# Keys written twice by ScalarE from PSUM, TensorE's groups written out, a new order of the steps

### What does this kernel compute?

```python
def _L1_xattn_ref(hidden_states, audio_kv, mask, Wq, Wk, Wv, Wo, ln_gamma, ln_beta, gate):
    a = _layer_norm(audio_kv, ln_gamma, ln_beta)
    Q = (hidden_states @ Wq.T)   # 16 heads of 16
    K = (a @ Wk.T)
    V = (a @ Wv.T)
    scores = jnp.einsum('bhtd,bhsd->bhts', Q, K) * HEAD_DIM ** -0.5
    attn = jax.nn.softmax(jnp.where(mask, scores, -jnp.inf), axis=-1)
    out = jnp.einsum('bhts,bhsd->bhtd', attn, V)
    return hidden_states + jnp.tanh(gate) * (out @ Wo.T)
...
x = _L0_xattn_ref(x, ctx_2048, ...)      # attention over channels, instance norm
x = _L1_xattn_ref(x, ctx_2048, mask, ...)
x = _L2_xattn_ref(x, ctx_2048, mask, ...)
x = _L3_xattn_ref(x, ctx_2048, ...)
```

### Which lines change?

ScalarE evicts K1 and K2 with two activations, one for each slot, straight into `kbd`; scale and bias carry the 0/1 column. GpSimd's `spread_keys` and the tile `k_tmp` go. VectorE makes `own_row` in the prologue, and ScalarE makes `own_bias` there. TensorE's loop over the groups becomes a Python loop, so its instructions for all 8 groups stand one behind the other; the other engines keep their loops. The lists `group_order` and `prologue_order` have new orders.

```diff
-    o += H(0) + L(0) + p("K2", 0) + p("Q1", 0) + nxt(("ST", 0)) + nxt(("ST", 1)) + p("V1", 0) + S(1, 0) + S(1, 1)
-    o += copied("V1", 0) + H(1) + L(1) + X(1, 0) + S(1, 2) + S(1, 3) + nxt(("ST", 2)) + p("V1", 1) + nxt(("ST", 3)) + X(1, 1)
-    o += p("K3", 0) + p("Q1", 1) + p("K2", 1) + X(1, 2) + X(1, 3) + nxt(("MV", 0)) + T(1, 0) + S(1, 4) + S(1, 5) + S(1, 6)
...
-    o += T(0, 5) + A(0, 2) + A(0, 3) + f("K1", 0) + f("K1", 1) + T(0, 6) + T(0, 7) + A(0, 4) + nxt(("E", "K1", 1)) + A(0, 5)
-    o += A(0, 6) + A(0, 7)
+    o += H(0) + p("V1", 0) + L(0) + p("K2", 0) + p("Q1", 0) + p("K2", 1) + nxt(("ST", 0)) + H(1) + nxt(("ST", 1))
+    o += p("K3", 0) + L(1) + S(1, 0) + S(1, 1) + S(1, 2) + S(1, 3) + X(1, 0) + X(1, 1) + p("Q1", 1) + p("V1", 1)
...
+    o += T(3, 1) + A(0, 4) + A(0, 5) + A(0, 6) + A(0, 7) + f("K1", 1) + p("PV", 1) + copied("PV", 1)
...
-        k_tmp = sb("k_tmp", [P, NK, TOK])
+        own_bias = sb("own_bias", [P, 2, 2, NK])
...
+                    if l == 2 and i == 0:
+                        used += [("P", "K2", 0), ("P", "K2", 1)]
...
-                    if i == 0:
-                        pe.wait_ge(k_spread, 4 * g + (2 + 2 * l))
+                    if l == 1 and i == 0:
+                        pe.wait_ge(keys_ready, g + 1)
...
-            with nc.Fori(0, NG - 1, engines=[pe.engine], hint_back_edge=True) as g:
+            for g in range(NG - 1):
                 iteration(g, False)
             iteration(NG - 1, True)
...
-                    act.wait_ge(k_spread, 2 * l - 1 + i + (ahead(g, 4) if l == 1 else 4 * g))
-                    act.activation(k_tmp[:, i, :], o[:], ACT.Identity, bias=k_bias[:, l - 1, i:i + 1]).then_inc(free, 1)
+                    for h in range(2):
+                        ins = act.activation(kbd[l - 1][:, i, :, h, :], o[:].rearrange("p (b s) -> p b s", s=C), ACT.Identity,
+                                             scale=own_row[:, h:h + 1], bias=own_bias[:, l - 1, h, i:i + 1])
+                    ins.then_inc(free, 1)
+                    if l == 1 and i:
+                        bk, n = fill(g, step, last)
+                        act.wait_ge(free, released(bk, n))
+                        act.sem_inc(keys_ready, 1)
...
-            def spread_keys(g, l, last):
-
-                for i in range(NK):
-                    bk, n = fill(g, ("P", f"K{l}", i), last)
-                    pool.wait_ge(freed[bk], released(bk, n))
-                    each = [P, GB, 2, C]
-                    pool.tensor_tensor(kbd[l - 1][:, i], k_tmp[:, i, :].rearrange("p (b s) -> p b s", s=C).unsqueeze(2).broadcast_to(each),
-                                       own_row[:].unsqueeze(1).unsqueeze(3).broadcast_to(each), ALU.mult).then_inc(k_spread, 1)
```

More of the change, by code:

```diff
@@ L83, in group_order @@
     o = [("SC", 0)]
-    o += H(0) + L(0) + p("K2", 0) + p("Q1", 0) + nxt(("ST", 0)) + nxt(("ST", 1)) + p("V1", 0) + S(1, 0) + S(1, 1)
-    o += copied("V1", 0) + H(1) + L(1) + X(1, 0) + S(1, 2) + S(1, 3) + nxt(("ST", 2)) + p("V1", 1) + nxt(("ST", 3)) + X(1, 1)
-    o += p("K3", 0) + p("Q1", 1) + p("K2", 1) + X(1, 2) + X(1, 3) + nxt(("MV", 0)) + T(1, 0) + S(1, 4) + S(1, 5) + S(1, 6)
-    o += S(1, 7) + X(1, 4) + T(1, 1) + X(1, 5) + X(1, 6) + p("V2", 0) + A(1, 0) + A(1, 1) + T(1, 2) + X(1, 7) + p("K3", 1)
@@ L88, in group_order @@
[L88 to L97, removed]
@@ L98, in group_order @@
-    o += T(0, 5) + A(0, 2) + A(0, 3) + f("K1", 0) + f("K1", 1) + T(0, 6) + T(0, 7) + A(0, 4) + nxt(("E", "K1", 1)) + A(0, 5)
-    o += A(0, 6) + A(0, 7)
+    o += H(0) + p("V1", 0) + L(0) + p("K2", 0) + p("Q1", 0) + p("K2", 1) + nxt(("ST", 0)) + H(1) + nxt(("ST", 1))
+    o += p("K3", 0) + L(1) + S(1, 0) + S(1, 1) + S(1, 2) + S(1, 3) + X(1, 0) + X(1, 1) + p("Q1", 1) + p("V1", 1)
+    o += copied("Q1", 1) + copied("V1", 1) + X(1, 2) + X(1, 3) + T(1, 0) + S(1, 4) + S(1, 5) + S(1, 6) + S(1, 7) + X(1, 4)
@@ new lines, in group_order @@
+    o += p("V3", 0) + X(1, 5) + T(1, 1) + copied("V3", 0) + nxt(("ST", 2)) + A(1, 0) + X(1, 6) + T(1, 2) + A(1, 1) + X(1, 7)
+    o += p("K3", 1) + p("AT1", 0) + A(1, 2) + T(1, 3) + p("O1", 0) + nxt(("ST", 3)) + A(1, 3) + copied("K3", 1) + H(2)
+    o += nxt(("MV", 0)) + p("V2", 0) + L(2) + p("AT1", 1) + f("V0", 0) + p("Q2", 0) + copied("V2", 0) + p("O1", 1) + H(3)
+    o += nxt(("E", "V0", 0)) + p("V3", 1) + copied("V3", 1) + L(3) + S(2, 0) + S(2, 1) + X(2, 0) + S(2, 2) + S(2, 3)
+    o += f("cT", 0) + p("Q2", 1) + X(2, 1) + f("xT", 0) + X(2, 2) + p("V2", 1) + X(2, 3) + S(2, 4) + S(2, 5) + T(2, 0)
@@ new lines, in group_order @@
+    o += X(2, 4) + X(2, 5) + S(2, 6) + S(2, 7) + f("Mn", 0) + f("Mn", 1) + T(2, 1) + X(2, 6) + A(2, 0) + nxt(("E", "Mn", 1))
+    o += X(2, 7) + T(2, 2) + A(2, 1) + f("Mm", 0) + f("Mm", 1) + T(2, 3) + f("cT", 1) + nxt(("E", "Mm", 1))
+    o += nxt(("E", "cT", 1)) + p("AT2", 0) + f("xT", 1) + f("V0", 1) + A(2, 2) + A(2, 3) + nxt(("E", "xT", 1)) + p("O2", 0)
+    o += f("nT", 0) + f("nT", 1) + p("AT2", 1) + S(3, 0) + p("XN", 0) + S(0, 0) + S(0, 1) + S(0, 2) + S(0, 3) + p("O2", 1)
+    o += f("K1", 0) + X(3, 0) + X(0, 0) + X(0, 1) + X(0, 2) + X(0, 3) + nxt(("E", "K1", 0)) + S(3, 1) + T(3, 0) + p("XN", 1)
@@ L100, in group_order @@
+    o += T(0, 0) + T(0, 1) + T(0, 2) + T(0, 3) + S(0, 4) + S(0, 5) + S(0, 6) + S(0, 7) + A(0, 0) + X(0, 4) + A(0, 1)
+    o += A(0, 2) + X(0, 5) + X(3, 1) + X(0, 6) + A(0, 3) + X(0, 7) + T(0, 4) + T(0, 5) + p("PV", 0) + T(0, 6) + T(0, 7)
+    o += T(3, 1) + A(0, 4) + A(0, 5) + A(0, 6) + A(0, 7) + f("K1", 1) + p("PV", 1) + copied("PV", 1)
     return o
@@ L117, in f @@
         return [("P", name, i)]
[L119 to L128, removed]
+    o = p("MT", "MS", "GT") + [("ST", 0)] + [("ST", 1)] + [("ST", 2)] + [("ST", 3)] + [("MV", 0)] + f("xT", 0) + [("NB", 0)]
+    o += f("xT", 1) + [("WB", 0)] + f("cT", 0) + f("cT", 1) + p("W0T") + [("NM", 1)] + p("Wq1") + [("NM", 0)] + p("Wk1")
+    o += [("TG", 0)] + p("Wv1", "Wo1", "Wq2") + f("nT", 0) + f("nT", 1) + p("Wk2", "W0", "Wo3T") + f("Mn", 0) + f("Mn", 1)
+    o += [("KB", 1)] + f("Mm", 0) + p("Wv2") + f("Mm", 1) + f("V0", 0) + p("VB1", "Wo2", "VW3") + [("KB", 2)] + [("S", 0, 0)]
+    o += [("S", 0, 1)] + [("OB", 1)] + [("X", 0, 0)] + p("M3") + [("X", 0, 1)] + f("K1", 0) + [("S", 0, 2)] + [("S", 0, 3)]
+    o += [("X", 0, 2)] + [("X", 0, 3)] + [("T", 0, 0)] + [("T", 0, 1)] + f("K1", 1) + f("V0", 1) + p("VB2") + [("T", 0, 2)]
+    o += [("T", 0, 3)] + [("S", 0, 4)] + [("S", 0, 5)] + [("A", 0, 0)] + [("S", 0, 6)] + [("S", 0, 7)] + [("A", 0, 1)]
+    o += [("X", 0, 4)] + [("X", 0, 5)] + [("A", 0, 2)] + [("X", 0, 6)] + [("X", 0, 7)] + [("T", 0, 4)] + [("T", 0, 5)]
+    o += [("A", 0, 3)] + [("T", 0, 6)] + [("T", 0, 7)] + [("A", 0, 4)] + [("A", 0, 5)] + [("OB", 2)] + [("A", 0, 6)]
+    o += [("A", 0, 7)]
     return o
@@ L306, in build @@
         norm_bias_ready, x_normed = sem("norm_bias_ready"), sem("x_normed")
-        m_hi, ctx_hi, k_spread, kv_ready = sem("m_hi"), sem("ctx_hi"), sem("k_spread"), sem("kv_ready")
+        m_hi, ctx_hi, kv_ready = sem("m_hi"), sem("ctx_hi"), sem("kv_ready")
+        own_ready, own_bias_ready, keys_ready = sem("own_ready"), sem("own_bias_ready"), sem("keys_ready")
         bias_step, o_product_ready = sem("bias_step"), sem("o_product_ready")
@@ L864, in bias_columns @@
                 act.wait_ge(bias_step, 2 * l - 1)
+                act.wait_ge(own_ready, 1)
+                for h in range(2):
+                    ins = act.activation(own_bias[:, l - 1, h, :], k_bias[:, l - 1, :], ACT.Copy, scale=own_row[:, h:h + 1])
+                ins.then_inc(own_bias_ready, 1)
+                act.wait_ge(own_bias_ready, l)
                 act.activation(v_bias_wide[:, l - 1], v_bias[:, l - 1, :].unsqueeze(2).broadcast_to([P, NK, P]), ACT.Copy).then_inc(bias_step, 1)
@@ L1060, in weight_step @@
                     dve.tensor_copy(mask_col[:], o[:, 0:B // 2]).then_inc(free, 1)
+                    dve.wait_ge(const_loaded, 16)
+                    dve.tensor_tensor(own_row[:], own_slot[:, 0:2], own_slot[:, 2:4], ALU.add).then_inc(own_ready, 1)
                 elif name == "GT":
@@ L1242, in _ @@
                                    ALU.mult).then_inc(o_product_ready, 1)
[L1243 to L1246, removed]
             with pool.Fori(0, NG - 1) as g:
@@ L1249, in _ @@
                 normalise(g)
-                spread_keys(g, 2, False)
-                spread_keys(g, 1, False)
-            spread_keys(NG - 1, 2, True)
 _WEIGHTS = ['L0_xattn_Wn', 'L0_xattn_bn', 'L0_xattn_Wm', 'L0_xattn_bm', 'L0_xattn_Wl', 'L0_xattn_bl', 'L0_xattn_Wo',
```

### What does the profiler show before the change?

One profiled execution on the slowest core, in us unless ns is written; L12 is line 12 of the kernel. 1 busy time (PEld: TensorE's weight loads), 2 busy tenths in 40 slices (PEclk: granted clock), 3 DMA queues, 4 the chain that ended last, 5 costly groups with the idle time before them and its releaser, 6 DMA issues.

```text
span 718.4 us, 21571 instructions
## 1 busy us (share of the span) xinstructions
PE 647.9 (90%) x8643; PEld 586.5 (82%) x8643; DVE 507.0 (71%) x1083; ACT 464.9 (65%) x893; POOL 202.1 (28%) x169
## 2 busy tenths in 40 slices
PE   2889899899998999989998999979899799999986
PEld 2878898798987888878897888969898688988885
DVE  5767689476883878757786568957688376884575
ACT  2897586484864856757656567557486384766772
POOL 6361600534005520048002380043500544003100
PEclk9899999899999999999999999999999899999999
DMA  6320001100020000200002000020002000000000
GB/s 161 110 64 2 2 2 53 43 2 2 2 92 3 2 1 2 93 3 2 2 2 93 2 2 2 4 92 2 2 2 79 16 2 2 2 31 2 3 2 30
DMA packets 18491, 18.18 MB, mean 25 GB/s; under 512 B 1828, under 2 KB 18340, under 8 KB 18404
## 3 DMA queue, kind: packets, MB, share of 16 engines
q1 hardware_dynamic: 17504, 16.42, 7.0%
q0 software_dynamic: 320, 0.26, 0.4%
q10 hardware_dynamic: 580, 0.14, 0.1%
HBM read 12.63 MB, written 4.19 MB: 23 GB/s over the span
## 4 chain that ended last, share of the span: by engine, by line
PE 52%; DVE 19%; ACT 18%; issue 10%; DMA 1%; DVEq 0%; POOL 0%; ACTq 0%; POOLq 0%
PE psum L381 10%; PE psum L383 8%; PE psum L382 8%; PE psum L592 6%; PE psum L668 4%; ACT work L785 4%; PE psum L612 4%; DVE negmax L972 4%; PE psum L661 3%; DVE state_lo L913 3%; ACT work L778 3%; ACT work L798 3%; DVE shifted L976 3%; ACT v L734 2%; ACT work L746 1%
## 5 line engine op out<-in xcount | busy, mean ns | idle before, releaser
L1170 POOL TENSOR_TENSOR kbd<-k_tmp,own_row 128x1024 f32<-128x1024 f32 x32 | 60.3, 1893 | 355.1 <-ACT k_tmp L729 355.1
L972 DVE TENSOR_REDUCE negmax<-psum 128x8 f32<-128x512 f32 x128 | 87.5, 683 | 52.7 <-PE psum L592 51.8
L785 ACT ACTIVATE work<-shifted 128x512 f32<-128x512 f32 x128 | 79.1, 631 | 28.2 <-DVE shifted L976 26.5
L976 DVE TENSOR_TENSOR shifted<-psum,negmax 128x512 f32<-128x512 f32 x128 | 88.5, 692 | 9.5 <-ACT work L785 4.5
L798 ACT ACTIVATE work<-psum,group_mask 128x512 f32<-128x512 f32 x128 | 79.9, 685 | 0.4
L612 PEld LDWEIGHTS psum<-const,work 64*128 64x128 f32 x1536 | 57.6, 139 | 23.3 <-issue 22.6
L612 PE MATMUL psum<-const,work 64*128 64x64 f32 x1536 | 66.7, 226 | 10.3 <-ACT work L785 6.0
L668 PEld LDWEIGHTS psum<-v,work 128*64 128x64 f32 x2048 | 63.3, 138 | 7.9 <-issue 5.3
L668 PE MATMUL psum<-v,work 128*64 128x34 f32 x2048 | 67.7, 225 | 1.1 <-ACT work L798 1.0
L592 PE MATMUL psum<-kbd,work 64*128 64x128 f32 x1024 | 67.2, 278 | 1.2
L592 PEld LDWEIGHTS psum<-kbd,work 64*128 64x128 f32 x1024 | 60.5, 188 | 5.1 <-issue 3.9
(11 more groups left out here) (186 smaller groups left out, 1752.9 us busy)
## 6 DMA issues: line engine op xcount, KB each, us to landing
x_raw<-in_x_dram SPq DMA_DIRECT2D x8, 512.0 KB, 3.6
c_raw<-in_ctx_dram SPq DMA_DIRECT2D x8, 512.0 KB, 4.5
out_dram<-attn SPq DMA_DIRECT2D x16, 256.0 KB, 4.0
mrow_u<-in_mask_dram SPq DMA_DIRECT2D x8, 64.0 KB, 4.3
kbd<-in_L_xattn_Wq_dram SPq DMA_DIRECT2D x2, 256.0 KB, 3.8
kbd<-in_L_xattn_Wk_dram SPq DMA_DIRECT2D x2, 256.0 KB, 4.2
kbd<-in_L_xattn_Wv_dram SPq DMA_DIRECT2D x2, 256.0 KB, 4.6
kbd<-in_L_xattn_Wo_dram SPq DMA_DIRECT2D x2, 256.0 KB, 5.7
```

The lines of the kernel that those rows point to most:

```text
L785: act.activation(e, shifted[:, i % 2, :].rearrange("t (c k) -> t c k", c=NK), ACT.Exp).then_inc(exps, 1)
L972: dve.tensor_reduce(negmax[:, i % 2, :], sv, AX_X, ALU.max, negate=True).then_inc(rowmax, 1)
L976: dve.tensor_tensor(shifted[:, i % 2, :].rearrange("t (j k) -> t j k", k=C), sv, negmax[:, i % 2, :].unsqueeze(2).broadcast_to([P, NJ, C]) ...
L1170: pool.tensor_tensor(kbd[l - 1][:, i], k_tmp[:, i, :].rearrange("p (b s) -> p b s", s=C).unsqueeze(2).broadcast_to(each), own_row[:].unsqu ...
```

### How fast was the old version?

| what | value |
|---|---|
| time, median of 3 runs | 717.98 us (715.17 to 719.41) |
| time of the profiled execution | 720.23 us |
| its span in the profile | 718.4 us |
| TensorE (PE) busy | 647.9 us (90%) |
| VectorE (DVE) busy | 507.0 us (71%) |
| ScalarE (ACT) busy | 464.9 us (65%) |
| GpSimd (POOL) busy | 202.1 us (28%) |
| mean granted TensorE clock | 0.973 |
| chain that ended last | PE 52%, DVE 19%, ACT 18%, issue 10% |

### What was predicted before the run?

TensorE was taken to bound the kernel, busy 76.65 of 79.80 us an iteration. Removing back-edge holes (19.4 us) and slow clock (8 us) gave 718 - 27 = 691 us, new order and new short waits cancelling; range 681 to 704 us.

### Did it help?

The edit saved 5.3% of the run time.

The changed kernel took 678.61 us (median of 4 runs, 678.14 to 680.43) against 717.26 us before: a ratio of 0.9466 with a 95% interval of 0.9431 to 0.95, or 39 us less. The profiled span fell from 718.4 to 676.7 us.

The account below looks back on a forecast made before the run.

Parts of the forecast that it names:

- 4 of new waits: With the holes gone the other engines have less slack, so 4 us were let come back as short waits.
- Writing TensorE's groups out removes the back edges: 27 us, nearly all on the path: At TensorE's six loop back edges: 19.4 us of waits plus about 8 us of slow clock behind them go.
- 8 us were estimated: Behind TensorE's six back edges: work at about half clock loses 1.4 us at a mean edge, about 8 us.
- The keys matter less, GpSimd's work is off the path: Key eviction: GpSimd loses 60.3 us off the path; ScalarE gains 22.3 us, under 3 us per iteration, in idle time.
- The new order may take 4 us; those two cancel: V1 ahead of Q1 at the boundary takes some 4 of TensorE's 12.0 us state wait, cancelling 4 us of short waits.
- The other side: Hole moves to instruction fetch, ScalarE's 22.3 us lands partly on the path, say 10 us: 728 us; slower by over 0.5%: 0.04.

### Why was the prediction wrong?

The prediction was 691 us, in a range of 681 to 704 us; the kernel took 678.6 us. Direction and bottleneck were right; the gain was 39 us and not 27. The step that failed is the one that gave the new order of the steps 4 us and cancelled them: it was worth 15 to 17 us.

**What the 39 us are.** The main cause is that TensorE stopped standing idle: its idle time fell by 33 us (70.5 to 37.1). The six waits at its loop's back edge, for nothing that the profile shows, went (the holes, 19.4 us), and so did its waits for the split of the state into a high and a low part (12.0 us); its waits for ScalarE's exponentials at the transposes fell from 10.2 to 1.9 us. All other waits together grew by some 6 us. Its busy time fell by 8 us (647.9 to 639.6), as it no longer falls to half clock behind a wait at the edge. The parts of the change, added one after the other in this order, took off in us:

| added | predicted | measured, from ratios of times | measured, from profiled spans |
|---|---|---|---|
| TensorE's loop written out | 23 (27, less 4 of new waits) | 16 | 21 |
| keys written by ScalarE | 0 | 5 | 6 |
| new orders | 4 | 17 | 15 |

**"Writing TensorE's groups out removes the back edges: 27 us, nearly all on the path."** The gross sum was right: the holes went, and busy time fell by 10.7 us with the loop alone written out, where 8 us were estimated. The net was lower: in the old order that gained 16 us by the times. Other waits grew by 9.4 us, 7.2 us of them for the split of the state, which the hole had hidden at the iteration's edge. The prediction let 4 us come back.

The unrolling is not the only cure of the holes. Everything but the unrolling took 676.1 us, no slower than the whole change. The new order ends an iteration on ten long matmuls, which run while the sequencer sits in its branch of 2.7 us. With these moved ahead of three of the last four weighted sums the looped kernel took 694.5 us, with the holes back, and the unrolled one 679.0 us. The prediction had the holes bound to the loop alone.

**"The keys matter less, GpSimd's work is off the path."** This step failed too, by a smaller size. In each iteration GpSimd's two multiplications of 1.89 us ran into the subtraction on VectorE that makes the state's low part. It took 3.20 us instead of 0.69 us, and TensorE waited 1.5 us for it. With the keys written by ScalarE, on top of the unrolling, the kernel went from 699.4 to 693.5 us, although ScalarE had 24.5 us more to do. That the collision is the cause of these 6 us is read from the trace and not shown by a run: with GpSimd's multiplications put back on unused data the kernel took 694.9 us, but that subtraction then took at most 0.95 us, so the collision was not there to be priced. That the keys are also ready sooner stands untested beside it.

**"The new order may take 4 us; those two cancel."** This is the step that failed most. With unrolling and keys in place the new orders took off 15 us (693.5 to 678.6; 17 by the ratios). TensorE's idle time fell by as much, from 52.4 to 37.1 us, at nearly the same busy time (639.0 and 639.6): the wait for the state's split went from 8.5 us to nothing that the profile lists, that of the transposes for one kind of ScalarE's exponentials from 8.0 to 0.6 us. The prediction weighed the order by one wait alone, gave it a third of that wait, and cancelled it against new short waits.

**The other side**, that the hole moves to where instructions are fetched and the kernel takes 728 us, fell: in the written-out kernels no wait of TensorE for nothing is longer than 1.0 us.

**Left open:** how the 15 us divide among the single moves of the order. Looped and unrolled with the new order (676.1 and 678.6 us) are not told apart: their ratios, 0.9456 and 0.9466, lie under 1 us from each other.

### What carries over to other kernels?

A hole at a loop's back edge has two cures: write the loop out, or end its body on a few instructions with much work each, so that the engine has a backlog while its sequencer branches. Before pricing a hole's removal, look at which other waits begin right behind it: here such waits took back up to half. Price a new order by every wait that it moves, and not by one. The work of an engine that is mostly idle can be on the path by what it blocks: compare the longest with the median duration of the same instruction on its neighbour (here 3.2 and 0.69 us).

### What did the runs show of the hardware that was not expected?

TensorE's branch at the loop's end recorded 2.7 to 3.3 us (medians) in each of the three looped kernels, with a prefetch hint at the loop's head in all, and 0.09 us when not taken. What it cost depended on how long the matmuls queued at its start still ran: 2.8 us of work left waits of 0.3 to 0.7 us at the six edges, 0.5 to 0.6 us left 2.4 to 3.5 us (the work left is read at the first two edges). ScalarE's and VectorE's loops in the same kernel, of some 105 and 125 instructions an iteration against over 2000 on TensorE, branch in 0.04 to 0.07 us, taken or not (ns as min/median/max):
```profile
L896 ACTq COMPARE_BRANCH  x7: 44/50/54, 133.1 to 649.6; - x7
L1152 DVEq COMPARE_BRANCH  x7: 50/56/67, 137.0 to 653.3; - x7
```
Whether the loop's length or the engine makes the difference is not shown.

A VectorE subtraction of two SBUF operands took 3.20 us instead of 0.69 us beside two GpSimd multiplications that ran back to back, and 0.95 us where the second multiplication waited for the first to be written.
